# A pre-norm decoder layer in one kernel: the second layer norm computed in self-attention, and cross-attention with three projection banks, another path for the score maxima, the mask on ScalarE and another VectorE order

## What was changed

The self-attention stage also normalises its result and stores it in a second HBM tensor `x1n`, which cross-attention loads for its projections; its own norm is gone. `add_bias` of a batch moves into the next batch. Projections rotate over three banks in place of two, and the exponentials' score buffers `psE` are two in place of three, so that `shifted` and `exps` are split into blocks 0 and 1, and block 2 later. The maxima are turned as one float32 value, and their high and low halves are made behind the turn, the high one on ScalarE and the low one on VectorE, straight in `q_st`. Three steps of the mask go to ScalarE. The order of VectorE's small operations among the maxima is another one. The diff, cut:

```diff
--- self-attention
+                    def norm_out(b, part):
+                        if part == 0:
+                            hold(dve, gate, o_ready, 2 * b + 2)
+                        if part == 3 and not below(b, 1):
+                            hold(dve, gate, n_stored, 16 * b)
+                        norm_of(xres, xn, nstats, nmv, nlnw, normed, SLN_STEPS * b, part)
...
                             if u in (2, 3) and not first:
                                 residual(b - 1, u - 2)
+                            if u == 4 and not first:
+                                norm_out(b - 1, 0)
+                                norm_out(b - 1, 1)
+                            if u in (5, 6) and not first:
+                                norm_out(b - 1, u - 3)
...
-                            if u == 7:
-                                add_bias(b)
+                            if u == 0 and not first:
+                                add_bias(b - 1)
--- cross-attention
+BANKS = 3
-        self.bank, self.fixed, self.b = at % 2, at // 2, b
+        self.bank = at % BANKS
...
-            pj = [c.enter_context(nc.psum_tensor(f"x_pj{i}", [P, 512], F32)) for i in range(2)]
+            pj = [c.enter_context(nc.psum_tensor(f"x_pj{i}", [P, 512], F32)) for i in range(BANKS)]
-            psE = [c.enter_context(nc.psum_tensor(f"x_psE{i}", [P, 512], F32)) for i in range(3)]
+            psE = [c.enter_context(nc.psum_tensor(f"x_psE{i}", [P, 512], F32)) for i in range(2)]
...
-                        sp.dma_start(xt[:], at(xv, b, "o p h d -> (o p) h d")).then_inc(x_loaded, 16)
+                        sp.dma_start(xt[:], at(nv, b, "o p h d -> (o p) h d")).then_inc(x_loaded, 16)
...
                     def turn_max(u, t, i):
 
-                        pe.wait_ge(m_ready, 2 * t + i + 1)
+                        pe.wait_ge(s_taken, 8 * t + 4 * i + 4)
                         o = bank(u)
                         for n in range(4):
-                            m = pe.transpose(o[:, n * HT:(n + 1) * HT], m3[i][:, 3 * n:3 * n + P].bitcast(F32), ident[0:HT, 0:HT])
+                            m = pe.transpose(o[:, n * HT:(n + 1) * HT], mx[:, 2 * i + n // 2, n % 2:n % 2 + 1].to_broadcast((HT, P)),
+                                             ident[0:HT, 0:HT])
...
                             if prev:
-                                shifted(n - 1, gp, 1)
+                                shifted(n - 1, gp, 1, (0, 1))
                             if nxt:
-                                project_k(U(f"K{ng}1"), ng, 1, U("C21") if g == 3 else None)
+                                project_k(U(f"K{ng}1"), ng, 1, *([U("C11")] if g == 3 else []))
+                            if prev:
+                                shifted(n - 1, gp, 1, (2,))
                             scores(n, g, 1, 1)
                             if prev:
                                 turn_max(U(f"M1_{g}"), n - 1, 1)
...
                             scores(n, g, 2, 0)
                             if prev:
                                 done(U(f"M1_{g}"))
-                                shifted(n - 1, gp, 2)
+                                shifted(n - 1, gp, 2, (0, 1))
...
-                    def high_max(t, i):
-
-                        act.wait_ge(s_taken, 8 * t + 4 * i + 4)
-                        act.activation(m3[i][:, 97:109:3], nmx[:, 2 * i:2 * i + 2, :].rearrange("p j h -> p (j h)"),
-                                       ACT.Copy).then_inc(m_high, 1)
+                    def high_max(u, g, i):
+
+                        o = full(u)
+                        act.activation(q_st[96:99, 4 * g + 2 * i:4 * g + 2 * i + 2, :],
+                                       o[96:99, 0:2 * T].rearrange("p (j t) -> p j t", j=2), ACT.Identity,
+                                       bias=ident[96:99, 96:97], scale=ident[96:99, 98:99]).then_inc(m_high, 1)
...
-                    def low_max(t, i):
-
-                        dve.wait_ge(m_high, 2 * t + i + 1)
-                        dve.tensor_tensor(m3[i][:, 98:110:3], nmx[:, 2 * i:2 * i + 2, :].rearrange("p j h -> p (j h)"),
-                                          m3[i][:, 97:109:3].bitcast(F32), ALU.subtract).then_inc(m_ready, 1)
+                    def low_max(u, n, g, i):
+
+                        dve.wait_ge(m_high, n)
+                        rows = q_st[96:99, 4 * g + 2 * i:4 * g + 2 * i + 2, :]
+                        dve.scalar_tensor_tensor(rows, pj[u.bank][96:99, 0:2 * T].rearrange("p (j t) -> p j t", j=2),
+                                                 less[96:99, 0:1], rows.bitcast(F32), ALU.mult, ALU.add).then_inc(pj_free[u.bank], 1)
...
                             maximum(n, 0, 0)
+                            if g == 1 and not last:
+                                low_x(b, 0)
+                                low_x(b, 1)
+                            elif g == 2 and not first:
+                                residual(unit_of(b, "O0"), b - 1, 0)
+                            elif g == 3 and not last:
+                                low_ctx(b, 2, 1)
                             maximum(n, 0, 1)
                             if nxt:
                                 low_k(b, ng, 0)
-                            if g == 0 and not last:
-                                norm(b + 1, 0)
-                            elif g == 1 and not last:
-                                mask(b + 1, 0)
...
```

More of the change, by code:

```diff
@@ L305, in batch @@
                                 store(b - 1)
-                            if u == 5:
+                            if u == 5 and more:
+                                load_x(b + 2)
+                            if u == 7:
                                 load_res(b)
-                                if more:
-                                    load_x(b + 2)
+                                if not first:
+                                    store_normed(b - 1)
                     batch(0, True, False, True)
@@ L570, in _, with norm_of @@
                     dve.wait_ge(const_loaded, 48)
+                    def norm_of(src, dst, st, m_v, wk, done, n, part):
+                        a, y, w = wk[:, 0:2], wk[:, 2:4], wk[:, 4:6]
+                        if part == 0:
+                            for h in range(2):
+                                dve.bn_stats(st[:, h, :], src[:, h, :]).then_inc(done, 1)
+                        elif part == 1:
+                            hold(dve, gate, done, n + 2)
+                            for h in range(2):
+                                dve.bn_aggr(m_v[:, h, :], st[:, h:h + 1, :]).then_inc(done, 1)
+                            dve.wait_ge(done, n + 4)
+                            dve.tensor_scalar(w, m_v[:, :, 1], EPS, None, ALU.add).then_inc(done, 1)
+                            dve.wait_ge(done, n + 5)
+                            dve.tensor_scalar(y.bitcast(I32), w.bitcast(I32), 1, None, ALU.arith_shift_right).then_inc(done, 1)
+                            dve.wait_ge(done, n + 6)
+                            dve.tensor_scalar(y.bitcast(I32), y.bitcast(I32), -1.0, float(0x5F3759DF), ALU.mult, ALU.add).then_inc(done, 1)
+                        elif part == 2:
+                            for i in range(3):
+                                dve.wait_ge(done, n + 7 + 3 * i)
+                                dve.tensor_tensor(a, y, y, ALU.mult).then_inc(done, 1)
+                                dve.wait_ge(done, n + 8 + 3 * i)
+                                dve.scalar_tensor_tensor(a, a, -0.5, w, ALU.mult, ALU.mult).then_inc(done, 1)
+                                dve.wait_ge(done, n + 9 + 3 * i)
+                                dve.scalar_tensor_tensor(y, a, 1.5, y, ALU.add, ALU.mult).then_inc(done, 1)
+                        else:
+                            dve.wait_ge(done, n + 16)
+                            for h in range(2):
+                                dve.tensor_scalar(dst[:, h, :], src[:, h, :], m_v[:, h, 0:1], y[:, h:h + 1], ALU.subtract,
+                                                  ALU.mult).then_inc(done, 1)
@@ L681, in _ @@
                         residual(B - 1, h)
+                    for part in range(4):
+                        norm_out(B - 1, part)
 def constants():
@@ L718 @@
 U_LAST = U_LAST + ["M1_4", "O0_end", "O1_end"]
+BANKS = 3
 class Bank:
     def __init__(self, at, b, per_batch):
-        self.bank, self.fixed, self.b = at % 2, at // 2, b
+        self.bank = at % BANKS
         self.n = at + b * per_batch
-        self.before = self.fixed + b * (per_batch // 2)
+        self.before = at // BANKS + b * (per_batch // BANKS)
         self.after = self.before + 1
@@ L812, in cross_attention @@
             mrow = sb(c, "mrow", [P, S2], F32R)
-            nmx = sb(c, "x_nmx", [HT, 4, 2])
-            m3 = [sb(c, f"m3{i}", [HT, 140], F32R) for i in range(2)]
+            mx = sb(c, "x_mx", [HT, 4, 2])
+            less = sb(c, "x_less", [P, 1])
             pt = [sb(c, f"x_pt{i}", [KR, 3, 2 * T]) for i in range(4)]
```

(128 more changed lines are left out.)

186 lines of the change are left out of this document (61 added, 125 removed).

## The computation

```python
x = x + self_attn(layernorm(x), W_in, b_in, W_out, b_out)      # 16 heads of 64, rotary, causal
x = x + cross_attn(layernorm(x), ctx, mask, Wq, Wk, Wv, Wo)    # 16 heads of 32
x = x + experts(layernorm(x), router_w, wg, wu, wd)            # 8 experts, top 2

def layernorm(x, eps=1e-05):
    m = mean(x, -1); v = var(x, -1)
    return (x - m) / sqrt(v + eps)

def cross_attn(x, context, context_mask, Wq, Wk, Wv, Wo):
    q = (x @ Wq)  ; k = (context @ Wk) ; v = (context @ Wv)    # split into heads
    scores = einsum('bhid,bhjd->bhij', q, k) * 32 ** -0.5
    scores = where(context_mask[:, None, None, :], scores, max_neg)
    attn = softmax(scores, axis=-1)
    return einsum('bhij,bhjd->bhid', attn, v) @ Wo
```

## The kernel as it stood

| | |
|---|---|
| time, median of 3 runs | 4295.62 us (4290.92 to 4310.62) |
| the profiled execution: its time, its span | 4304.71 us, 4302.9 us |
| busy over the span: PE, PEld | 3812.3 us (89%), 3266.1 us (76%) |
| busy over the span: DVE, ACT, POOL | 2426.6 us (56%), 1691.6 us (39%), 1301.1 us (30%) |
| PE busy from 1400 to 1700 us, in cross-attention | 262.29 us of 300.00 |
| PE busy from 3200 us to the end, in the experts | 1061.33 us of 1103.00 |
| maxima `x_nmx<-x_psS` | 512, 477.9 us busy, mean 933 ns |

### Profiler output for the unedited kernel

How to read it: one execution, slowest core, us unless ns; L and a number is a source line. 1 busy time by engine, 2 the same in 40 slices (tenths; PEclk the granted TensorE clock), 3 DMA queues, 4 the chain that set the end, 5 groups by cost and what they waited for, 6 DMA issues and landing times. The chain is left out here.

```text
span 4302.9 us, 86046 instructions
## 1 busy us (share of the span) xinstructions
PE 3812.3 (89%) x28101; PEld 3266.1 (76%) x28101; DVE 2426.6 (56%) x5561; ACT 1691.6 (39%) x4360; POOL 1301.1 (30%) x1202
## 2 busy tenths in 40 slices
PE   6999999999678888888888889574999999999997
PEld 5878778787467777777777777364988988988986
DVE  4777777767456666666666665366333343333342
ACT  3544444445334444444444444210333333333332
POOL 1333333333225454444445545301010120111010
PEclk8999999999889999999999999755999999999998
DMA  3111212111233333333333333232232332332331
GB/s 107 50 45 49 53 39 54 43 49 49 81 83 88 88 97 89 87 88 83 92 89 92 93 92 75 68 104 60 81 109 85 106 113 84 102 113 84 105 98 57
DMA packets 315231, 346.89 MB, mean 81 GB/s; under 512 B 44879, under 2 KB 231735, under 8 KB 315156
## 3 DMA queue, kind: packets, MB, share of 16 engines
q1 hardware_dynamic: 305556, 318.33, 27.5%
q0 software_dynamic: 9600, 27.58, 2.3%
HBM read 189.05 MB, written 31.31 MB: 51 GB/s over the span
## 5 line engine op out<-in xcount | busy, mean ns | idle before, releaser
L1452 DVE TENSOR_REDUCE x_nmx<-x_psS 112x1 f32<-112x752 f32 x512 | 477.9, 933 | 419.2 <-PE x_psS L1055 418.7
L2183 DVE TENSOR_TENSOR hid<-e_psU,act_g 128x280 f32<-128x280 f32 x256 | 115.1, 450 | 760.2 <-PE e_psU L34 760.2
L968 POOL TENSOR_TENSOR part<-x_pt 125x448 f32<-125x448 f32 x256 | 293.2, 1145 | 777.4 <-ACT x_pt L1271 776.9
L1271 ACT ACTIVATE x_pt<-x_psE 125x448 f32<-125x448 f32 x768 | 362.3, 545 | 371.9 <-PE x_psE L1067 370.4
L1055 PE MATMUL x_psS<-k_st,q_st 97*112 97x376 f32 x1024 | 296.8, 372 | 113.4 <-DVE x_nmx L1452 100.2
L549 POOL TENSOR_TENSOR qks<-qks,cos 128x448 f32<-128x448 f32 x128 | 151.4, 1183 | 766.1 <-DMA qks<-qk 766.1
L2011 POOL TENSOR_TENSOR ex_y<-ex_y,ex_cur 112x2560 f32<-112x2560 f32 x8 | 45.5, 5688 | 1041.8 <-ACT ex_y L2159 1041.8
L32 PE MATMUL pj<-xT_hi,win_hi 128*128 128x224 f32 x1024 | 306.6, 299 | 1.4 <-DVE xT_lo L607 1.3
L32 PE MATMUL e_psG<-ex_hi,g_hi 128*128 128x280 f32 x1024 | 299.6, 293 | 8.0 <-DVE g_lo L2177 6.7
L970 POOL TENSOR_TENSOR part<-part,x_pt 125x448 f32<-125x448 f32 x256 | 293.5, 1147 | 20.1
L2116 ACT ACTIVATE act_g<-e_psG 128x280 f32<-128x280 f32 x256 | 103.8, 405 | 497.5 <-PE e_psG L34 497.4
(11 more groups left out here) (281 smaller groups left out, 11007.2 us busy)
## 6 DMA issues: line engine op xcount, KB each, us to landing
k_st<-kT SPq DMA_DIRECT2D x768, 93.8 KB, 2.1
raw_g<-in_L_ffn_wg SPq DMA_DIRECT2D x128, 256.0 KB, 3.2
raw_u<-in_L_ffn_wu SPq DMA_DIRECT2D x128, 256.0 KB, 3.4
raw_d<-in_L_ffn_wd SPq DMA_DIRECT2D x128, 256.0 KB, 2.7
qks<-qk SPq DMA_DIRECT2D x512, 56.0 KB, 1.9
q_st<-qT SPq DMA_DIRECT2D x384, 56.0 KB, 2.0
ctxt<-in_ctx SPq DMA_DIRECT2D x16, 1125.0 KB
xt<-in_x SPq DMA_DIRECT2D x16, 448.0 KB, 4.7
```

The lines of the kernel that those rows point to most:

```text
L968: pool.tensor_tensor(part[:], pt[j][:, 0, :], pt[j][:, 1, :], ALU.add).then_inc(parted, 1)
L1271: act.activation(pt[j][:, i, :], psE[i][0:KR, 0:2 * T], ACT.Exp, scale=XD ** -0.5).then_inc(exp_done, 1)
L1452: dve.tensor_reduce(nmx[:, j, h:h + 1], psS[0:HT, :, 0:376], AX.XY, ALU.max, negate=True).then_inc(s_taken, 1)
L2183: dve.tensor_tensor(h[i][:, halves[s]], psU[:, 0:CH], act_g[i][:, halves[s]], ALU.mult).then_inc(S["mul"], 1)
```

## Expected

TensorE was taken to set the pace in cross-attention, not full because it waits for VectorE. Savings of 60 plus 67 us, less 22 and 8 us, gave about 97 us net: 4199 us, 4125 to 4275 us for 8 cases in 10.

## Timing with the edit

Change in run time: -5.3%.

The kernel takes 4072.69 us (median of 4 runs, 4069.14 to 4073.9) against 4295.22 us before: a ratio of 0.9474, with a 95% interval of 0.945 to 0.9499. That is 222.5 us less.

A forecast was written before the change was run, and what follows sets the result against it.

The forecast's parts named there:

- Self-attention was forecast to get 8 us slower: Self-attention: a norm of some 5 us more a batch fits VectorE's room but delays maxima, costing 8 us.
- The waits for a bank: Cross-attention: TensorE's waits for a free projection bank, about 66 us over the stage; a third bank removes 60 us.
- The waits for a maximum: Cross-attention: TensorE's waits for maxima freeing the score buffer, 101 us over the stage; two thirds, 67 us, go.
- The new wait for the low half of the maxima: Cross-attention: low half follows ScalarE's 537 ns copy before shifted scores; perhaps 0.7 us, twice a batch, costing 22 us.
- 127 less 22: Cross-attention: 60 us of bank waits plus 67 us of maximum waits saved, against 22 us for the low half.

## Review

### Why the prediction was wrong

The forecast was 4199 us (4125 to 4275 us), a gain of about 97 us. The measured time is 4072.69 us, a gain of 222.5 us: faster as forecast, but outside the range. The main cause of the measured outcome is that TensorE lost most of its waits for VectorE and ScalarE, and with them most of its stretches at the lower clock: in cross-attention its idle time fell from 190.3 to 66.1 us, and in self-attention its wait for late probabilities from 49.3 to 7.4 us. Three parts carry it:

- The third projection bank: with two banks in the changed kernel the time rose from 4072.7 to 4186.8 us, 114 us.
- The norm taken out of cross-attention: put back there, with its third piece one maximum later than in the kernel before, the time rose to 4155.6 us, 82 us; moved in the old kernel beside self-attention's wait it gave about 55 us.
- One wait of ScalarE in self-attention: changed alone in the old kernel it gave 58.0 us.

They don't add up with the rest exactly, as each waits behind another. The sum that does is the path in which wait, norm and all else follow each other: 58, then 55, then 114 us, of which the last exists only with the third bank. With everything but that bank the kernel took the same 4186.8 us as the old one with wait and norm alone. How the 114 us divide is open in part: with the bank and VectorE's old order the time was 4129.6 us, and the bank, the mask's move and the two score banks were not run alone.

Point by point:

- Self-attention was forecast to get 8 us slower, since a further norm would delay VectorE in a nearly full stage. It got 62.5 us shorter. This is the step that failed most, by 70 us, where the forecast as a whole missed by 126 us. The forecast put the changed wait of ScalarE's copy, now for a score product in place of the output product, at nothing: ScalarE stood 9.5 us in each batch until an output product was through, and TensorE lost 49.3 us to the probabilities that came late; with this wait alone changed in the old kernel the time fell by 58.0 us. TensorE's 17 us of idle time in 400 us were in the table of busy times, and the forecast did not ask what ended it. The norm itself cost nothing there: beside the changed wait VectorE rose with it from 302.79 to 334.96 us in 400, TensorE stayed at 400.00 of 400.00 us, and the first score product of cross-attention came at 1156.7 in place of 1157.2 us.
- The waits for a bank were priced at 66 us, of which 60 us were to go. As idle time 80.3 us went (81.9 to 1.6 us), so the mechanism was right; but taking the bank out of the changed kernel cost 114 us, with the slower matmuls (23.5 us more busy time) and an order that builds on the bank.
- The waits for a maximum were forecast to lose 67 us; they lost 77.3 us (100.2 to 22.9 us). The reason given, norm, mask and split between the maxima, was right only in part. In the old order norm and maxima did collide: with the norm moved away the wait was 61.5 us. In the new order the norm put back left it at 22.9 us, and cost instead about 3.5 us a batch in front of the turn of x. The split put back ahead of the turn brought 13.2 us of it back. The mask's share was not measured.
- The new wait for the low half of the maxima was forecast at 22 us and is 19.9 us. Its price was a guess of 0.7 us on a copy of 537 ns, which then took 717 ns, so the near hit is in part luck. And the wait has no gain beside it: with the split ahead of the turn the kernel took 4061.9 us.
- The term that is missing from the sum is TensorE's clock. The forecast counted idle time alone, 127 less 22 makes 105 us in cross-attention; measured are 124 us of idle time and 43.8 us of busy time for the same matmuls (1331.67 to 1287.86 us), with a granted clock of 0.96 before and 0.99 after. The mean of one score matmul fell from 372 to 359 ns over the kernel, while its median stayed (339 and 338 ns) and its longest is 657 ns: fewer ran at the lower level of 1.2 GHz. The kernel before had shown this, with 0.96 beside the waits and 0.99 where TensorE was nearly full.

The Trainium skill (Perfetto Trace Analysis, Optimization Strategy) reads the same gap coming again and again on the engine that should be full as a possible sign of too little SBUF or PSUM for the next tile. The trace agrees: in the kernel before, four kinds of bank wait, the longest of each 1.2 to 1.7 us, came 15 or 32 times; with two banks in the changed kernel five kinds came, the longest of each 0.8 to 1.2 us, again 15 or 32 times; with three banks 1.6 us of such waits are left in the stage.

### What to carry to other kernels

Where TensorE sets the pace, ask for every window of busy time below the span what ended the idle part, also in stages that a change seems only to burden, and read each changed wait of a diff: one semaphore that asks for too late an event stopped an engine that looked half idle for 9.5 us a batch, and cost 58 us. Price a removed gap with the matmuls that follow it at the lower clock: here 124 us of idle time brought 44 us of busy time with them. Try a new order together with the buffer that it relies on: here the new order gave nothing with two banks beside the split, the mask's move and the two score banks; the third bank beside the same three gave 57 us with the old order; and all together gave 114 us. And test a new path for a value by itself: the split behind the turn was carried along, probably at a small loss.

### What the runs showed of the hardware

Small VectorE operations with both inputs in SBUF can take as long as a GpSimd operation beside them. The changed kernel with the norm back in cross-attention, VectorE's timeline and then GpSimd's:

```profile
1978.96 0.16 DVE L1459 SCALAR_TENSOR_TENSOR x_lnw<-x_lnw 112x2 f32<-112x2 f32 x1
1979.15 1.12 DVE L1461 SCALAR_TENSOR_TENSOR x_lnw<-x_lnw 112x2 f32<-112x2 f32 x1
```

```profile
1979.12 1.14 POOL L995 TENSOR_TENSOR part<-x_pt 125x448 f32<-125x448 f32 x1 [0.82 <-ACT x_pt L1321]
```

They end at 1980.27 and 1980.26 us, and the same form took 0.16 us just before. The Trainium skill (SBUF — State Buffer, Who interferes with whom) has a VectorE instruction with two SBUF inputs contend with one of GpSimd that reads SBUF, and the rows agree. So what a small operation costs depends on what GpSimd does beside it: the 112x4 low half of the maxima took 778 ns on average in the kernel before, and 360 ns in the changed kernel with the split ahead of the turn, where it stands elsewhere among the maxima. In the timeline of the kernel before from 1200 to 2560 us, the 15 of these low halves that had no GpSimd operation beside them took 0.15 to 0.17 us each, and the 97 beside one 0.86 us on average.

ScalarE was not cheaper for the work it took over: the copy of the mask takes 824 ns there and took 542 ns on VectorE, and the copy of the maxima with scale and bias taken from memory takes 717 ns against 537 ns. ScalarE has room for the time, being busy 697.54 of 1354 us, but the copy of the maxima isn't off the path: VectorE waited 26.1 us for it, 1254 to 2404 us, ahead of the low half for which TensorE waited 19.9 us in the stage. No run shows what the mask's copy costs there.
